# The last expert chunk of a fused attention and mixture-of-experts kernel, worked in pieces of three tiles and one

### What does this kernel compute?

```python
x = x + layernorm(attention(layernorm(x)))
# experts, on z = layernorm(x); comb holds the 8 normalised top weights of each token, else 0
g = einsum('th,ehi->eti', z, gate_proj)        # 32 experts, inner width 96
u = einsum('th,ehi->eti', z, up_proj)
o = einsum('eti,eih->eth', silu(g) * u, down_proj)
y = einsum('eth,te->th', o, comb)
x = x + layernorm(y)
```

### What does the change do?

In the last step (chunk 23 of batch 1) silu, the products, the high part and the low part each run on the first 384 tokens and then on the last 128. The high and low parts go to buffers that nothing uses any more (`zH` and `zL` of batch 0) instead of half 1 of `gluH` and `gluL`. The gate product of this step comes ahead of `turn_sums` on TensorE. The token rows of the last three chunks are formed for tiles 0 to 2, all three chunks, and then for tile 3. The last norm's two groups are tiles 0 to 2 and tile 3 instead of two pairs. The number of matmuls is the same.

```diff
--- before.py
+++ after.py
@@ -40,6 +40,7 @@
 LN_EPS = 1e-5
 QKV = 3 * D_MODEL
 FRONT, BACK = (0, 1), (2, 3)
+LAST_TILES = (0, 1, 2), (3,)
 ROW_CHUNKS = 3
 TURNED_CHUNKS = CHUNKS - ROW_CHUNKS
 LOWEST = -3e38
@@ -130,6 +131,7 @@
         ]
         outT = turned[:, 0]
         lastH, lastL = guH[:, 0, 0:D_MODEL], guL[:, 0, 0:D_MODEL]
+        last_gluH, last_gluL = zH[:, 0, 0, :], zL[:, 0, 0, :]
         moe = att
 
         psum = ctx.enter_context(nc.psum_tensor("psum", [P, 8, 512], F32))
@@ -388,8 +390,8 @@
                     step(j, c + (s0 + j), c + (2 + j), c + (1 + j))
             pool.wait_ge(dnH_ready, STEPS)
             nc.gpsimd.tensor_tensor(lastL, w_raw[:, CHUNKS - 1, GU:W_CHUNK], lastH, ALU.subtract).then_inc(dnL_ready, 1)
-            for n, pair in zip(LN_LAST, (FRONT, BACK)):
-                inverse_root(n, slice(pair[0], pair[1] + 1))
+            for n, tiles in zip(LN_LAST, LAST_TILES):
+                inverse_root(n, slice(tiles[0], tiles[-1] + 1))
 
         @block.tensor
         def _(pe):
@@ -579,20 +581,25 @@
                         nc.tensor.matmul(row_bank(t)[:, k * P:(k + 1) * P], outT[:, 1, k, t * P:(t + 1) * P], ident,
                                          start=k == 0, stop=False, is_transpose=True, skip_group_check=True)
 
-            def rows_down(j, s, stop=False):
-
-                high, low = (lastH, lastL) if stop else (dnH[:, j, :], dnL[:, j, :])
+            def rows_down(j, s, n):
+
                 pe.wait_ge(dnL_ready, s + 1)
                 pe.wait_ge(gluL_ready, s + 1)
-                for t in range(TILES):
+                for t in LAST_TILES[n]:
                     c = slice(t * P, (t + 1) * P)
-                    for n, (g, d) in enumerate(((gluH, high), (gluH, low), (gluL, high))):
-                        mm = nc.tensor.matmul(row_bank(t), g[:, j, c], d, start=False, stop=stop and n == 2,
+                    for g, d in ((gluH, dnH), (gluH, dnL), (gluL, dnH)):
+                        nc.tensor.matmul(row_bank(t), g[:, j, c], d[:, j, :], start=False, stop=False, skip_group_check=True)
+
+            def last_rows(n):
+
+                pe.wait_ge(dnL_ready, STEPS)
+                pe.wait_ge(gluL_ready, STEPS + n)
+                for t in LAST_TILES[n]:
+                    c = slice(t * P, (t + 1) * P)
+                    for g, d in ((last_gluH, lastH), (last_gluH, lastL), (last_gluL, lastH)):
+                        mm = nc.tensor.matmul(row_bank(t), g[:, c], d, start=False, stop=d is lastH and g is last_gluL,
                                               skip_group_check=True)
-                    if stop:
-                        mm.then_inc(moe_psum, 1)
-                if not stop:
-                    mm.then_inc(down_psum, 1)
+                    mm.then_inc(moe_psum, 1)
 
             def turn_back(b):
 
@@ -695,11 +702,13 @@
             gate_up(1, 1, STEPS - 3)
             down(0, STEPS - 4, stop=True)
             gate_up(1, 0, STEPS - 2)
+            gate(1, 1, STEPS - 1)
             turn_sums()
-            gate_up(1, 1, STEPS - 1)
-            rows_down(1, STEPS - 3)
-            rows_down(0, STEPS - 2)
-            rows_down(1, STEPS - 1, stop=True)
+            up(1, 1, STEPS - 1)
+            for n in range(len(LAST_TILES)):
+                rows_down(1, STEPS - 3, n)
+                rows_down(0, STEPS - 2, n)
+                last_rows(n)
 
         @block.scalar
         def _(act):
@@ -823,11 +832,26 @@
             def center_output(b):
                 center(LN_MOE[b], moe[:, b], moe_rows(b), moe_back)
 
+            def last_silu():
+
+                act.wait_ge(gate_psum, STEPS)
+                act.wait_ge(gluL_ready, STEPS - 2)
+                for tiles in LAST_TILES:
+                    c = slice(tiles[0] * P, (tiles[-1] + 1) * P)
+                    nc.scalar.activation(glu[:, 1, c], bank(BANK_G + 1)[:, c], ACT.Silu).then_inc(silu_ready, 1)
+
+            def last_high_glu():
+
+                for n, tiles in enumerate(LAST_TILES):
+                    c = slice(tiles[0] * P, (tiles[-1] + 1) * P)
+                    act.wait_ge(glu_ready, STEPS + n)
+                    nc.scalar.copy(last_gluH[:, c], glu[:, 1, c]).then_inc(gluH_ready, 1)
+
             def center_last():
 
-                for n, pair in zip(LN_LAST, (FRONT, BACK)):
+                for n, tiles in zip(LN_LAST, LAST_TILES):
                     act.wait_ge(shift_ready, n + 1)
-                    for t in pair:
+                    for t in tiles:
                         nc.scalar.activation(moe[:, 1, t, :], moe_rows(1)[t], ACT.Identity,
                                              bias=shift[:, n, t:t + 1]).then_inc(moe_back, 1)
 
@@ -925,8 +949,8 @@
             silu(0, STEPS - 2)
             high_glu(0, STEPS - 2)
             split_last()
-            silu(1, STEPS - 1)
-            high_glu(1, STEPS - 1)
+            last_silu()
+            last_high_glu()
             center_last()
 
         @block.vector
@@ -1170,16 +1194,31 @@
             def center_output(b):
                 center(LN_MOE[b], moe[:, b], moe_rows(b), moe_front)
 
-            def last_norm(n, pair):
-
-                take_stats(n, moe_rows(1), pair, lambda t: dve.wait_ge(moe_psum, banks_done(MOE_BANKS, 1, t)))
-                variance(n, pair)
-                r = slice(pair[0], pair[1] + 1)
+            def last_step():
+
+                pieces = [slice(tiles[0] * P, (tiles[-1] + 1) * P) for tiles in LAST_TILES]
+                g = (CHUNKS - 1) % GROUPS
+                for n, c in enumerate(pieces):
+                    dve.wait_ge(silu_ready, STEPS + n)
+                    nc.vector.tensor_tensor(glu[:, 1, c], glu[:, 1, c], weight_tiles[1][:, g, c],
+                                            ALU.mult).then_inc(first_product, 1)
+                    dve.wait_ge(up_psum, STEPS)
+                    dve.wait_ge(first_product, STEPS + n)
+                    nc.vector.tensor_tensor(glu[:, 1, c], bank(BANK_U + 1)[:, c], glu[:, 1, c], ALU.mult).then_inc(glu_ready, 1)
+                for n, c in enumerate(pieces):
+                    dve.wait_ge(gluH_ready, STEPS + n)
+                    nc.vector.tensor_tensor(last_gluL[:, c], glu[:, 1, c], last_gluH[:, c], ALU.subtract).then_inc(gluL_ready, 1)
+
+            def last_norm(n, tiles):
+
+                take_stats(n, moe_rows(1), tiles, lambda t: dve.wait_ge(moe_psum, banks_done(MOE_BANKS, 1, t)))
+                variance(n, tiles)
+                r = slice(tiles[0], tiles[-1] + 1)
                 nc.vector.tensor_scalar(shift[:, n, r], mv[:, n, r, 0], -1.0, None, ALU.mult).then_inc(shift_ready, 1)
 
-            def last_result(n, pair):
-
-                for t in pair:
+            def last_result(n, tiles):
+
+                for t in tiles:
                     dve.wait_ge(moe_back, len(BACK) + t + 1)
                     add_normed(n, t, moe[:, 1, t, :], moe[:, 1, t, :], x1[:, 1, t, :]).then_inc(result_ready, 1)
 
@@ -1289,11 +1328,11 @@
             step(1, (CHUNKS - 4) % GROUPS, 0, STEPS - 4)
             step(1, (CHUNKS - 3) % GROUPS, 1, STEPS - 3, lambda: out_of_psum(1))
             step(1, (CHUNKS - 2) % GROUPS, 0, STEPS - 2)
-            step(1, (CHUNKS - 1) % GROUPS, 1, STEPS - 1)
-            last_norm(LN_LAST[0], FRONT)
-            last_norm(LN_LAST[1], BACK)
-            last_result(LN_LAST[0], FRONT)
-            last_result(LN_LAST[1], BACK)
+            last_step()
+            for n, tiles in zip(LN_LAST, LAST_TILES):
+                last_norm(n, tiles)
+            for n, tiles in zip(LN_LAST, LAST_TILES):
+                last_result(n, tiles)
 
 
 # ---- launch: one core; the host lays data out, constants depend on shapes alone ----
```

### What did one profiled run look like?

How to read it: one execution, slowest core, us unless ns; L and a number is a source line. 1 busy time by engine, 2 the same in 40 slices (tenths; PEclk the granted TensorE clock), 3 DMA queues, 4 the chain that set the end, 5 groups by cost and what they waited for, 6 DMA issues and landing times.

```text
span 255.4 us, 3821 instructions
## 1 busy us (share of the span) xinstructions
PE 246.7 (97%) x1168; PEld 201.9 (79%) x1168; DVE 172.6 (68%) x341; ACT 137.9 (54%) x272; POOL 126.2 (49%) x113
## 2 busy tenths in 40 slices
PE   7999999999999999999999999999999999999991
PEld 2688889886888888878888888888888888888880
DVE  3768658378798767586656658976666566666645
ACT  3568681825665564585555445555555554545432
POOL 1422311227657555446565537656574756556512
PEclk9999999999999999999999999999999999999997
DMA  6999910164000000000004700110000000000002
GB/s 206 350 429 422 423 71 3 37 193 108 0 3 1 0 0 3 0 0 0 1 3 126 205 8 3 42 42 0 0 0 0 0 0 0 0 0 0 0 3 82
DMA packets 7709, 17.64 MB, mean 69 GB/s; under 512 B 1488, under 2 KB 4688, under 8 KB 6928
## 3 DMA queue, kind: packets, MB, share of 16 engines
q1 hardware_dynamic: 7424, 17.22, 19.2%
q10 hardware_dynamic: 272, 0.26, 0.3%
HBM read 16.29 MB, written 1.18 MB: 68 GB/s over the span
## 4 chain that ended last, share of the span: by engine, by line
PE 84%; DVE 7%; ACT 3%; DMA 2%; issue 1%; POOLq 0%; DVEq 0%; POOL 0%; SPq 0%; ACTq 0%
PE psum L408 49%; PE psum L397 32%; DVE split L1128 2%; PE psum L423 2%; DMA w_att<-in_w_qkvo 2%; ACT split L803 1%; PE psum L590 1%; DVE stats L949 1%; DVE y_sb L1030 1%; DVE glu L1138 1%; DVE glu L1134 1%; DVE glu L1152 1%; ACT L787 1%; POOLq L54 0%; PE psum L531 0%
## 5 line engine op out<-in xcount | busy, mean ns | idle before, releaser
L341 POOL TENSOR_TENSOR guL<-w_raw,guH 128x512 fp32r<-128x512 f32 x48 | 64.1, 1336 | 81.9 <-ACT guH L770 81.9
L408 PE MATMUL psum<-zH,guH 128*128 128x512 f32 x192 | 75.5, 393 | 0.0
L408 PE MATMUL psum<-zH,guL 128*128 128x512 f32 x192 | 74.8, 389 | 0.0
L397 PE MATMUL psum<-split 128*128 128x512 f32 x270 | 69.3, 391 | 0.8 <-DVE split L1128 0.8
L1128 DVE TENSOR_TENSOR split<-glu,split 128x512 fp32r<-128x512 f32 x48 | 49.5, 1032 | 28.0 <-ACT split L803 27.9
L345 POOL TENSOR_TENSOR split<-w_raw,split 128x256 fp32r<-128x256 f32 x47 | 50.4, 1072 | 21.0 <-ACT split L775 21.0
L397 PEld LDWEIGHTS psum<-split 128*128 128x128 f32 x270 | 50.2, 188 | 12.5 <-DVE split L1128 1.7
L408 PE MATMUL psum<-zL,guH 128*128 128x512 f32 x192 | 59.2, 389 | 0.0
L803 ACT CAST split<-glu 128x512 fp32r<-128x512 f32 x48 | 29.8, 622 | 32.0 <-DVE glu L1138 23.9
L770 ACT CAST guH<-w_raw 128x512 fp32r<-128x512 f32 (+1 forms) x48 | 29.8, 622 | 24.8 <-PE psum L408 24.8
L797 ACT ACTIVATE glu<-psum 128x512 f32<-128x512 f32 x48 | 28.6, 597 | 27.1 <-PE psum L408 18.4
(11 more groups left out here) (115 smaller groups left out, 196.3 us busy)
## 6 DMA issues: line engine op xcount, KB each, us to landing
w_raw<-in_ffn_w SPq DMA_DIRECT2D x6, 1536.0 KB, 16.4
turned<-comb_rows SPq DMA_DIRECT2D x12, 128.0 KB, 3.0
kv<-comb_rows SPq DMA_DIRECT2D x12, 128.0 KB, 3.1
w_att<-in_w_qkvo SPq DMA_DIRECT2D x4, 256.0 KB, 4.8
out<-att SPq DMA_DIRECT2D x8, 128.0 KB, 1.8
x_sb<-in_x SPq DMA_DIRECT2D x3, 256.0 KB, 5.0
turned<-comb_rows SPq DMA_DIRECT2D x8, 64.0 KB, 2.0
kv<-comb_rows SPq DMA_DIRECT2D x8, 64.0 KB, 2.1
```

Source lines behind the costliest of these rows:

```text
L341: nc.gpsimd.tensor_tensor(guL[:, j, :], w_raw[:, c, 0:GU], guH[:, j, :], ALU.subtract).then_inc(guL_ready, 1)
L397: return nc.tensor.matmul(dst, lhs, rhs, start=start, stop=stop)
L408: mm = nc.tensor.matmul(dst, a, right[second], start=start and n == 0, stop=stop and n == last)
```

### How long did it take before?

| | us |
|---|---|
| time, median of 3 runs (lowest to highest) | 257.92 (257.8 to 257.98) |
| profiled execution, its own time | 257.43 |
| its span in the trace | 255.4 |
| TensorE busy | 246.7 (97%) |
| VectorE busy | 172.6 (68%) |
| ScalarE busy | 137.9 (54%) |
| GpSimd busy | 126.2 (49%) |

### What was predicted before the run?

Bound by TensorE up to its last microseconds, so only the tail can move: 0.7 to 0.8 us earlier, less 0.1 for small pieces, gives 0.65 to 0.7 of 257.92 us; predicted 257.25 us, range 256.9 to 257.7.

### What happened to the run time?

New time over old: 0.9969, so close to no change.

| | before | after |
|---|---|---|
| time, median (lowest to highest), 7 runs each | 257.80 us (257.42 to 257.98) | 256.88 us (256.61 to 257.39) |
| ratio, 95% interval | | 0.9969 (0.9957 to 0.9981) |
| profiled execution, its own time | 257.43 us | 257.39 us |
| its span | 255.4 us | 255.3 us |

The kernel is faster by 0.31%, which on 257.8 us is 0.80 us (0.49 to 1.11). The two profiled executions differ by next to nothing, since the one of after is the slowest of its seven. In these two executions the reason lies at the start, where the change does nothing: VectorE's stats of the second batch wait for their input load. The rows are from VectorE's timelines of before, then of after.

The account below looks back on a forecast made before the run.

Parts of the forecast that it names:

- The step on TensorE: Tail on TensorE: 36 row products run without a gap once ScalarE's high part has own buffers, ending about 249.5 instead of 249.83 us.
- The term of the norm: Behind TensorE: one tile's stats left, then four results back to back (1.76 us) to about 252.4, 0.7 to 0.8 us earlier.
- The deduction for small pieces: Taken off the gain for work in small pieces: 0.1 us, leaving a sum of 0.65 to 0.7 us.
- the gate product moved ahead of the turned sums: Last step on TensorE: gate free 0.87 us sooner, but the up product ends when it did and still holds the first piece.
- the last store: End of the kernel, behind the last result: the last store needs the same 1.8 us as before.
- The way to the other side: VectorE's pieces of 384 and 128 tokens delay the low part, hold TensorE, end 0.3 us later, 258.2 us; slower 0.06.

### Why was the prediction right, and where its terms were off?

The change is worth 0.80 us (ratio 0.9969, interval 0.9957 to 0.9981), where 0.65 to 0.7 us was forecast. The forecast time of 257.25 us was for a kernel before of 257.92; by the ratio that one gives 257.12 us. The median measured was 256.88 us, 0.02 below the forecast range of 256.9 to 257.7; the kernel before, measured beside it, had 257.80. The way of the gain was as forecast, a little on TensorE and more behind it; that the sum came so near is in part luck, as is shown below.

**The main cause** is that the rows are now formed tile group by tile group, so that the norm of the first three tiles runs while TensorE still works on the fourth, together with a norm group of one tile at the end. With the old row order and the old pairs of tiles put back, and everything else of the change kept, the kernel took 257.49 us against 257.67 before (ratio 0.9994, interval 0.9984 to 1.0003), and its last result came 0.80 us later, counted from the first row product of the chunks before the last, as all times from here on are (7.79 us against 6.99). At the end of the span 0.61 us of it are left (10.02 against 9.41), and the ratios of the two kernels lie 0.64 us apart. With the old row order alone put back the last result was 0.73 us later (7.72), so the grouping by itself brings only 0.07 us there, and it loses 0.12 us at the end of the span (10.14 against 10.02). The new order with the old pairs was not run. Its worth can be estimated: with rows and norm both in two pairs the last result came 2.88 us behind the last row product, with three tiles and one 2.52, and with the old order and pairs 3.32. Put behind rows that end at 4.47 us, 2.88 gives 7.35, so that the order alone would bring about 0.44 us and the small last group the other 0.36.

**The step on TensorE: it gains little, as forecast.** The forecast was that its 36 row products would run without a gap, ending at about 249.5 instead of 249.83 us, since the high part no longer waits for its buffer. Counted from the first row product they end after 4.47 us instead of 4.84, so 0.37 us were gained where 0.3 was forecast. The buffers alone do not do it with the new order of the rows: with the chain on all 512 tokens at once, in buffers of its own, the end was 4.80 us and the last result 0.34 us later. The forecast counted the pieces as a cost only.

**The term of the norm was too small.** The forecast put the last result at 252.4, which is 7.4 us after the first row product, and it came after 6.99. It had the fourth tile's stats end 5.06 us after the first row product (measured 4.94) and the first result start 0.55 us behind them (measured 0.38: 250.78 to 251.16 us in the timeline). That stretch is an aggregate of 0.18, a variance step of 0.15 and a shift of 0.14 us, on one tile, which overlap at their ends. The four results took 1.67 us, not 1.76.

**The deduction for small pieces had the wrong reason.** The forecast took 0.1 us off for them. The products with up, of 384 and 128 tokens (0.56 and 0.29 us, against 0.69 us for 512), lay under the row products and held nothing up. The Trainium skill's page "Perfetto Trace Analysis", section "Optimizing Scalar/DVE Operations", says that each VectorE and ScalarE operation carries a fixed cost of access, given there as about 60 ns on VectorE for SBUF and 125 for PSUM, with about twice that in the profiled duration. The trace agrees that there is a fixed part: between 128 and 512 tokens this product, which reads PSUM, grows by 0.40 us, or 1.04 ns for each token, which leaves 0.16 us. That is less than twice the 125 ns, and the measured figure decides. Here it is paid on an engine that is waiting anyway.

**Two costs were left out.** First, the gate product moved ahead of the turned sums: the forecast saw no gain in it, rightly, but no cost either. It costs 0.16 to 0.17 us: from the last matmuls of the step before to the first row product it took 4.25 us, with the gate behind the sums 4.09, and before the change 4.08. A part of it is a wait that the forecast did not see: GpSimd has the low part of the gate's weights ready only at 241.97 us, and the early gate starts 0.14 us behind it, at 242.11. Less the 0.68 us by which the trace of after is shifted from its start on, it began 0.73 us sooner than before (242.16), where the forecast had 0.87. Second, the forecast let the last store take the same time. From the end of the last result to the end of the span, read to the hundredth, it took 2.22 us before (253.16 to 255.38) and 2.42 after (252.83 to 255.25). The stores' rows, of before and then of after (durations of the issues in ns, shortest, median and longest, and the first and last start in us), show why:

```profile
L325 SPq DMA_DIRECT2D out<-att x4: 332/372/412, 251.6 to 253.2; - x4
```

```profile
L327 SPq DMA_DIRECT2D out<-att x4: 332/432/460, 251.7 to 253.0; - x4
```

Before, the last store is issued as soon as its result is there (253.16, issued 253.2). After, the results come some 0.40 us apart without a pause, an issue takes 0.43 us in the median and up to 0.46, and the last one starts at 253.0, nearly 0.2 us after its result. The seven traces bear this out. In the three kernels whose norm works in pairs the stretch is 2.22 to 2.23 us, and in the four with three tiles and one it is 2.41 to 2.42; two of these kernels, both with the old order of the rows, differ in this grouping alone (2.23 and 2.42). That it is the time of an issue that delays the last store is read from the rows; no run changed the stores. The Trainium skill's page "Perfetto Trace Analysis", section "What "DMA-bound" means", says that the slices of the issuing sequencer are the generation of descriptors and not the moving of data; the trace fits that, as these issues take about 0.4 us and the data land 1.8 us after the issue in the median.

**The sum.** Counted from the first row product 1.18 us are gained at the last result (8.17 to 6.99): 0.38 with the old order and the old pairs, by TensorE's rows without a gap, and 0.80 by the order and the groups. The early gate takes back 0.17 and the stores 0.20, which leaves 0.81 us, beside the 0.80 measured. The forecast came near by luck: its last result was 0.42 us too late, it left out 0.37 us of costs, and it took off 0.1 us for the pieces that was not there. These nearly cancel.

**The way to the other side** was that small pieces on VectorE could hold TensorE at the last rows, for a time of 258.2 us. It did not come about with three tiles and one. It does exist: with two and two TensorE waited 0.37 us for the low part, and the kernel took 257.66 us against 257.74 before (ratio 0.9996, interval 0.9986 to 1.0006), no slower, but with next to nothing left of the gain.

### What carries over to other kernels?

At the end of a kernel, count what stands behind the last matmul, and order the matmuls so that most tiles finish early and the work behind them runs under the rest. Splitting the work behind them without reordering the matmuls brought 0.07 us here at the last result and nothing at the end of the kernel; both together brought 0.80 and 0.61 us. Cut unevenly: the first group must be large enough to cover the delay of the chain that feeds it (18 row products did with the chain in pieces, 12 did not), the last as small as can be. And anchor two traces at the first instruction of the changed stretch before comparing: here a load at the start had shifted one of them by 0.68 us, nearly the whole gain.

### What was not expected of the hardware?

- The first 128x512 matmul behind the eight transposes (the sums turned into rows) lasts 0.48 us in the timelines instead of 0.39, and the next one starts 0.31 to 0.32 us behind it instead of 0.23. No row shows what it waits for. The first matmul of the early gate, which waited for GpSimd, looks the same (0.47 and 0.31). With the gate ahead of the transposes two products start this way instead of one, which costs 0.08 to 0.09 us, and with the idle time of some 0.06 us ahead of the gate this comes to about the 0.16 us of the early gate.
- The queue of the stores is close to its rate at the end: four issues of 128 KB take 0.33 to 0.46 us each. With results about 0.40 us apart and no pause the kernel ends 2.41 to 2.42 us behind the last result, with a pause between two pairs 2.22 to 2.23. By this reading results that come faster still would shorten the end by less than their gain.
- After a wait of TensorE for the low part, the first row product starts 0.15 us after the end of the VectorE operation that released it (247.57 to 247.72 us with the chain on all 512 tokens at once), and the next starts 0.19 us behind it instead of 0.12.
